# Merge of the list of partial sums: one product picks every key, one comparison makes thirteen one-hots, banks are handed over by threes; half of the first matrix group loaded in advance

## What was changed

The merge now transposes the keys (one column for each of the 26 tiles) and compares the row of tile numbers of all 91 steps with the partition's number. The product of the two, less 128 times the block, gives for every step the column of keys that it needs. One comparison of 128x1664 numbers then makes the thirteen one-hots of a round, with no tile registers on VectorE. It is issued ahead of the adds of the round before. TensorE hands over and takes banks by threes: a product waits for the adds of the three steps that used its bank, not for a whole round. In the second layer, the upper half of the first matrix group is loaded before the last two pieces are stored, and only the lower half is loaded behind them.

```diff
@@ -296,7 +296,9 @@
         MS = (MR + 1) * MERGES
         merge_i = prod[0:1, 512:512 + 2 * MS + LG].bitcast(I32)
         merge_f = prod[:, 0:4 * MS + LG]
-        assert 4 * MS + LG <= 512
+        assert 4 * MS + LG <= 512 and 3 * G8 + LG + P + MS <= STEPS * ROWW
+        keyfT = rows[0:LG, 3 * G8 + LG:3 * G8 + LG + P]
+        chosen = rows[0:LG, 3 * G8 + LG + P:3 * G8 + LG + P + MS]
         mtile_i, mblk_i = merge_i[:, 0:MS], merge_i[:, MS:2 * MS]
         mlast_i = merge_i[:, 2 * MS:2 * MS + LG - 1]
         mstep_f, mtile_f, mblk_f = (merge_f[0:1, j * MS:(j + 1) * MS] for j in range(3))
@@ -570,6 +572,10 @@
                     signal_pairs(steps[4 * u:4 * u + 1])
                     store_windows(2 * i + u, u)
                     signal_pairs(steps[4 * u + 1:4 * u + 4])
+            lower = PAIRS // 2 * WC
+            for u in range(2):
+                sp.wait_ge(sem(f"adj_stored{u}"), 16 * (PAIRS // STRIDE // 2 + 1) + 1)
+            sp.dma_start(adj_s[0][:, lower:2 * lower], adj_d[:, lower:2 * lower]).then_inc(sem("adj_loaded0"), 16)
             steps = load_counts(SP_, finished_i[:, NV // 2 - 4:NV // 2], 1, ARING + ASTEPS)
             signal_pairs(steps[0:1])
             store_windows(NV // STRIDE - 2, 0)
@@ -582,7 +588,7 @@
             def load_adjacency(g, u):
                 sp.dma_start(adj_s[u], adj_d[:, bass.ds(g * (PAIRS * WC), PAIRS * WC)]).then_inc(sem(f"adj_loaded{u}"), 16)
 
-            load_adjacency(0, 0)
+            sp.dma_start(adj_s[0][:, 0:lower], adj_d[:, 0:lower]).then_inc(sem("adj_loaded0"), 16)
             sp.wait_ge(sem("x1_split"), NB // EC)
             load_adjacency(1, 1)
             with sp.Fori(0, AGROUPS // 2 - 1) as i:
@@ -1158,14 +1164,19 @@
                 last = turn(bank[0][:, g * HEADS:(g + 1) * HEADS], mT[:, g * P:(g + 1) * P], ident[0:HEADS, 0:HEADS])
             last.then_inc(sem("att_turned"), 1)
             pe.wait_ge(sem("keys_made"), 3)
-            mm(bank[4][:, 0:MS], ones1, mblk_f, start=True, stop=True).then_inc(sem("att_turned"), 1)
+            mm(bank[5][0:LG, 0:MS], ones1[:, 0:LG], mtile_f, start=True, stop=True)
+            turn(bank[6][0:LG, 0:P], keyf, ident).then_inc(sem("att_turned"), 1)
+            pe.wait_ge(sem("keys_made"), 4)
+            mm(bank[4][:, 0:MS], keyfT, chosen, start=True, stop=False)
+            mm(bank[4][:, 0:MS], ones1, mblk_f, start=False, stop=True).then_inc(sem("att_turned"), 1)
             with pe.Fori(0, MR // 2) as i:
                 for par in range(2):
                     r = 2 * i + par
                     regs = load_regs(PE_, mtile_i[:, bass.ds(r * MERGES, MERGES)], LG - 1)
-                    pe.wait_ge(sem("macc_done"), MERGES * r + 1)
+                    pe.wait_ge(sem("mhot_made"), r + 1)
                     for j in range(MERGES):
-                        pe.wait_ge(sem("mhot_made"), MERGES * r + j + 1)
+                        if j % 3 == 0:
+                            pe.wait_ge(sem("macc_done"), MERGES * r + min(j + 3, MERGES) + 1)
                         mm(bank[2 + j // 3][:, j % 3 * AW:(j % 3 + 1) * AW],
                            hot[:, (par * MERGES + j) * P:(par * MERGES + j + 1) * P],
                            plist[:, bass.ds(regs[j] * ROWW, AW)], start=True, stop=True).then_inc(sem("msum_made"), 1)
@@ -1255,7 +1266,7 @@
             with pe.Fori(0, AGROUPS // 2) as i:
                 for u in range(2):
                     g = 2 * i + u
-                    pe.wait_ge(sem(f"adj_loaded{u}"), 16 * (i + 1))
+                    pe.wait_ge(sem(f"adj_loaded{u}"), 16 * (i + 2 - u))
                     pe.wait_ge(sem("agg_done"), (g + 1) * PAIRS)
                     a3 = adj_s[u].rearrange("p (w c) -> p w c", c=WC)
                     o = bank[u][:, 0:PAIRS * WIN].rearrange("p (w d) -> p w d", d=WIN)
@@ -1748,46 +1759,45 @@
             v.tensor_copy(mtile_i, mtile_f)
             then(v.tensor_tensor(mblk_f, mstep_f, mtile_f, ALU.subtract))
             v.tensor_scalar(mblk_i, mblk_f, float(NB - 1), None, ALU.min)
-            then(v.tensor_scalar(mblk_f, mblk_f, float(P), None, ALU.mult))
-            dve.sem_inc(sem("keys_made"), 1)
+            v.tensor_scalar(mblk_f, mblk_f, -float(P), None, ALU.mult)
             dve.wait_ge(sem("att_turned"), ROUNDS + 1)
             then(v.tensor_copy(keyf, bank[1][:, 0:G8:HEADS]))
+            dve.sem_inc(sem("keys_made"), 1)
             dve.wait_ge(sem("att_turned"), ROUNDS + 3)
-            then(v.tensor_copy(mbase, bank[4][:, 0:MS]))
-            dve.wait_ge(sem("att_turned"), ROUNDS + 2)
+            v.tensor_copy(keyfT, bank[6][0:LG, 0:P])
+            then(v.tensor_scalar(chosen, bank[5][0:LG, 0:MS], pcol[0:LG], None, ALU.is_equal))
             dve.sem_inc(sem("keys_made"), 1)
             then(v.tensor_copy(factor, bank[0][:, 0:G8]))
             v.tensor_tensor(pl[:, :, 0:P].rearrange("p g (h d) -> p g h d", d=DK),
                             pl[:, :, 0:P].rearrange("p g (h d) -> p g h d", d=DK),
                             g8(factor).unsqueeze(3).to_broadcast([P, LG, HEADS, DK]), ALU.mult)
             then(v.tensor_tensor(den, den, g8(factor), ALU.mult))
-            dve.sem_inc(sem("macc_done"), 1)
-
-            def merge_hot(r, par, j, tiles):
-
-                v.tensor_scalar(hot[:, (par * MERGES + j) * P:(par * MERGES + j + 1) * P], iota_f,
-                                mbase[:, bass.ds(r * MERGES + j, 1)], keyf[:, bass.ds(tiles[j], 1)],
-                                ALU.add, ALU.is_equal).then_inc(sem("mhot_made"), 1)
-
-            tiles = load_regs(DVE_, mtile_i[:, 0:MERGES], LG - 1)
-            for j in range(MERGES):
-                merge_hot(0, 0, j, tiles)
+            dve.wait_ge(sem("att_turned"), ROUNDS + 4)
+            then(v.tensor_copy(mbase, bank[4][:, 0:MS]))
+            dve.sem_inc(sem("macc_done"), MERGES + 1)
+
+            def merge_hots(r, par):
+
+                v.tensor_tensor(by_block(hot[:, par * MERGES * P:(par + 1) * MERGES * P]),
+                                iota_f.unsqueeze(1).to_broadcast([P, MERGES, P]),
+                                spread(mbase[:, bass.ds(r * MERGES, MERGES)], P), ALU.is_equal).then_inc(sem("mhot_made"), 1)
+
+            merge_hots(0, 0)
             with dve.Fori(0, MR // 2) as i:
                 for par in range(2):
                     r = 2 * i + par
+                    merge_hots(r + 1, 1 - par)
                     into = load_regs(DVE_, mblk_i[:, bass.ds(r * MERGES, MERGES)], NB - 1)
-                    tiles = load_regs(DVE_, mtile_i[:, bass.ds((r + 1) * MERGES, MERGES)], LG - 1)
                     for j in range(MERGES):
-                        dve.wait_ge(sem("macc_done"), MERGES * r + j + 1)
+                        dve.wait_ge(sem("macc_done"), MERGES * (r + 1) + j + 1)
                         if j % 3 == 0:
                             dve.wait_ge(sem("msum_made"), MERGES * r + min(j + 3, MERGES))
                         a = acc2[:, bass.ds(into[j] * AW, AW)]
                         v.tensor_tensor(a, bank[2 + j // 3][:, j % 3 * AW:(j % 3 + 1) * AW], a,
                                         ALU.add).then_inc(sem("macc_done"), 1)
-                        merge_hot(r + 1, 1 - par, j, tiles)
-
-
-            dve.wait_ge(sem("macc_done"), MR * MERGES + 1)
+
+
+            dve.wait_ge(sem("macc_done"), (MR + 1) * MERGES + 1)
             acc3, acc2_3, X3 = by_block(acc, SUMW), by_block(acc2, AW)[:, :, 0:SUMW], by_block(X)
             rd = stat[:, 8 * EC:8 * EC + EC * HEADS]
             rd3 = rd.rearrange("p (b h) -> p b h", h=HEADS)
```

## What the kernel has to compute

```python
# 206250 edges sorted by dst, 6250 nodes of 128 features, 8 heads of 16
att = (q_e * k_rot).sum(-1) * rel_pri[edge_type] / sqrt_dk
seg_max = jax.ops.segment_max(att, dst, num_segments=n)
ex = jnp.exp(att - seg_max[dst])
denom = jax.ops.segment_sum(ex, dst, num_segments=n)[dst] + 1e-16
out_e = (msg * (ex / denom)[:, :, None]).reshape(-1, out_dim)
aggr = jax.ops.segment_sum(out_e, dst, num_segments=n)
...
# then a typed linear layer, two layer norms, giving x; the second layer:
agg = jax.ops.segment_sum(x[src], dst, num_segments=N)
h = (1.0 + eps) * x + agg
h = jax.nn.relu(_batchnorm(h @ W1 + b1, g1, be1))
h = jax.nn.relu(_batchnorm(h @ W2 + b2, g2, be2))
return h + x        # and a last layer norm
```

## Where the time went without the edit

| what | value |
|---|---|
| median of 3 runs | 4132.47 us (4131.91 to 4139.54) |
| profiled execution, its own time | 4137.38 us |
| its span | 4135.6 us |
| PE busy | 3140.4 us (76%) |
| DVE busy | 3042.6 us (74%) |
| POOL busy | 1707.2 us (41%) |
| ACT busy | 1263.4 us (31%) |
| granted TensorE clock, mean | 0.865 |

### Profiler output for the unedited kernel

The page is one execution under the profiler, slowest core; times in us unless marked ns, Lnnn a source line. Parts: engine busy times, 40 slices in busy tenths (PEclk is TensorE's granted clock), DMA queues, the critical chain, the costliest instruction groups (busy, mean ns, idle before and its releaser), DMA issues.

```text
span 4135.6 us, 87200 instructions
## 1 busy us (share of the span) xinstructions
PE 3140.4 (76%) x21401; PEld 2106.9 (51%) x21402; DVE 3042.6 (74%) x10761; ACT 1263.4 (31%) x1961; POOL 1707.2 (41%) x1758
## 2 busy tenths in 40 slices
PE   5986888788888888888888863756666666599993
PEld 3754655565555556565665543234444444355551
DVE  2568887777778777777777766899999999633335
ACT  3640111111111111111111110349898888400005
POOL 3015777777777777777777744000000000000000
PEclk9997988888888887878778875669999999899996
DMA  5342333333333333333333320002222222445431
GB/s 146 124 166 80 114 111 112 111 113 111 112 112 111 112 112 112 112 111 111 111 112 112 112 65 20 0 16 116 109 116 109 116 115 110 183 207 218 191 137 31
DMA packets 169391, 465.50 MB, mean 113 GB/s; under 512 B 57047, under 2 KB 90323, under 8 KB 167074
## 3 DMA queue, kind: packets, MB, share of 16 engines
q0 software_dynamic: 82336, 223.26, 18.7%
q1 hardware_dynamic: 80734, 236.21, 14.9%
q10 hardware_dynamic: 6116, 4.21, 0.5%
HBM read 335.87 MB, written 130.13 MB: 113 GB/s over the span
## 4 chain that ended last, share of the span: by engine, by line
POOL 32%; PE 25%; DVE 22%; issue 14%; ACT 2%; DMA 2%; DVEq 2%; ACTq 1%; SPq 1%; POOLq 0%
POOL arena L627 32%; PE psum L1266 11%; DVE arena L1943 10%; PE psum L1251 3%; DVE work L1939 3%; PE psum L986 2%; PE psum L1054 1%; PE psum L990 1%; PE psum L1102 1%; DVEq L389 1%; ACT work L695 1%; DVE work L1608 1%; PE psum L1204 1%; PE psum L998 1%; DVE acc L1633 1%
## 5 line engine op out<-in xcount | busy, mean ns | idle before, releaser
L627 POOL DMA_INDIRECT arena<-kvtab,work x1664 | 1592.6, 957 | 736.0 <-issue 505.1
L695 ACT ACTIVATE work<-psum 128x784 f16<-128x784 f32 (+4 forms) x986 | 709.0, 734 | 523.0 <-PE psum L1043 331.3
L1054 PE MATMUL psum<-Qsplit,work 128*128 x5028 | 684.5, 253 | 143.7 <-DVE work L1648 81.0
L1102 PE MATMUL psum<-work 128*128 128x136 f32 x3360 | 718.9, 348 | 38.1 <-DVE acc L1633 21.7
L1251 PE MATMUL psum<-arena,work 128*128 128x392 f16 x2400 | 514.0, 347 | 276.4 <-DVE arena L1943 178.9
L1054 PEld LDWEIGHTS psum<-Qsplit,work 128*128 128x128 bf16 x5028 | 499.5, 100 | 334.9 <-issue 199.1
L1102 PEld LDWEIGHTS psum<-work 128*128 128x128 f32 x3360 | 552.7, 231 | 146.2 <-DVE acc L1633 111.9
L1943 DVE TENSOR_SCALAR arena<-arena,keyslot 128x392 f16<-128x392 f16 x2400 | 581.1, 317 | 0.0
L1251 PEld LDWEIGHTS psum<-arena,work 128*128 128x128 f16 x2400 | 319.5, 144 | 471.0 <-issue 452.9
L1633 DVE TENSOR_TENSOR acc<-psum,acc 128x136 f32 x1680 | 487.6, 290 | 92.3 <-PE psum L1102 55.7
L1648 DVE TENSOR_TENSOR work<-arena,psum 128x512 f32<-128x512 f32 x416 | 275.1, 681 | 343.6 <-DMA arena<-kvtab,work 324.0
(11 more groups left out here) (340 smaller groups left out, 2446.3 us busy)
## 6 DMA issues: line engine op xcount, KB each, us to landing
adj_d<-work SPq DMA_DIRECT2D x112, 784.0 KB, 3.3
work<-adj_d SPq DMA_DIRECT2D x8, 5488.0 KB, 16.1
arena<-adj_d SPq DMA_DIRECT2D x8, 5488.0 KB, 15.6
arena<-kvtab,work POOLq DMA_INDIRECT x1664
kvtab<-work SPq DMA_DIRECT2D x49, 512.0 KB, 2.6
list_d<-work SPq DMA_DIRECT2D x420, 4.5 KB
work<-reset_d SPq DMA_DIRECT2D x104, 64.0 KB
work<-rec_d SPq DMA_DIRECT2D x105, 56.0 KB
```

Of the source, the lines that this page charges most:

```text
L627: return pool.indirect_dma_start(to, None, table, bass.IndirectOffsetOnAxis(ap=idx, axis=0))
L695: return act.activation(to, of, ACT.Copy, **kw)
L1054: last = mm(bank[Q_BANK[q]][:, j * P:(j + 1) * P], hotT[:, t * P:(t + 1) * P], Qsplit[:, bass.ds(regs[t] * (3 * P) + part * P, P)], start= ...
L1102: mm(bank[5 + t % RING // 2][:, t % 2 * 256:t % 2 * 256 + SUMW], hot_step((u + 1) % 2, t), rows3[:, t, 0:SUMW], start=True, stop=True).the ...
```

## Timing with the edit

Change in run time: -0.55%.

| | before | after |
|---|---|---|
| median | 4132.47 us (4131.50 to 4139.54, 5 runs) | 4113.37 us (4107.39 to 4116.47, 5 runs) |
| profiled execution, its own time | 4137.38 us | 4116.47 us |
| its span | 4135.6 us | 4114.7 us |
| granted TensorE clock, mean | 0.865 | 0.869 |

The ratio of the means of the five runs is 0.9945, which is 22.7 us less, with a 95% interval of 0.9934 to 0.9956: 18 to 27 us less. The medians differ by 19.1 us.

A forecast was written before the change was run, and what follows sets the result against it. VectorE was taken to bound the merge, by serial adds and register fillings between rounds. The merge's 18 us and the half load's 7 to 8 us made about 25 us, giving 4107 us, range 4100 to 4117 us.

The forecast's parts named there:

- The adds are serial on VectorE, and idle while registers are filled; two fillings become one.: Merge: VectorE bounds it with serial adds; its sequencer fills 26 registers between rounds, and 13 take 2.94 us.
- The first add comes 5 us sooner after the rescaling.: Start of the merge: first add at about 2512.2 us, 5 us sooner, with 1.2 us for added product and transpose.
- Adds with nothing between them start 0.44 us apart, the gaps are 3.3 us, and the merge is 18 us shorter.: Merge: six rounds of 5.7 us and five gaps of 3.3 us make 51 us, ending near 2563.5 us.
- The new comparison of 1,664 columns takes 1.8 us and hides under the filling.: Merge, once a round: 1.8 us at the rescaling's rate; all but the first two hide under the remaining filling.
- Half of the 15.92 us load, moved ahead, saves 7 to 8 us.: Second layer's first matrix group: half its load, moved beside stores that leave the queue idle, saves 7 to 8 us.
- The products behind the load keep the gain.: Matrix products after the first group's load: bound by TensorE, so the 7 to 8 us gain stays.

## Looking back

### Why the prediction was right, and where one term was not

The forecast was 4107 us, 25 us less, within 4100 to 4117 us; the kernel took 4113.37 us, 19.1 us less by the medians, 18 to 27 us less by the ratio.

The main cause of the shorter time is that VectorE no longer loads the tile numbers of a round into registers between rounds. Such a load stops VectorE's sequencer, and with it the adds. The merge had thirteen of them, nine of about 2.95 us and four of about 1.1 us, 31 us in all; the changed kernel has six, four of 2.95 us and two of 1.1 us, 14 us in all. The merge, from the rescaling of the list to its end, went from 78.5 to 58.3 us. With thirteen separate comparisons and no tile registers it took 58.8 us; with the same comparisons and the tile registers put back and used it took 78.4 us, and that kernel's time was that of the kernel before (ratio 0.9998, 0.9988 to 1.0008). The seven loads that went took 17 us by themselves; when they were put back the merge took 19.6 us more, and what makes up the difference no run tells apart.

Step by step:

- *The adds are serial on VectorE, and idle while registers are filled; two fillings become one.* Right, and shown by those two kernels. The Trainium skill, "Runtime: NRT & Kernel Launch", section "Instruction fetch mechanics", puts a register load from HBM at about 200 ns a register. An estimate by that page is 2.6 us for thirteen. The numbers loaded here lie in an on-chip buffer, and the traces have 2.95 us for most loads and 1.1 us for some: near the estimate for most only.
- *The first add comes 5 us sooner after the rescaling.* It was 8.4 us behind the rescaling's start instead of 13.9 us: 5.5 us. The added product and transpose cost 0.3 us ahead of the rescaling and the copy of the result 0.4 us behind it, where 1.2 us had been allowed.
- *Adds with nothing between them start 0.44 us apart, the gaps are 3.3 us, and the merge is 18 us shorter.* The adds were mostly 0.46 us apart; the five gaps were 1.7 to 3.8 us, 2.8 us on average, as two of the six loads left took 1.1 us, where the forecast had 2.94 us for every load. The merge was 20.2 us shorter behind the rescaling's start and 19.9 us net.
- *The new comparison of 1,664 columns takes 1.8 us and hides under the filling.* It took 1.88 us, and hid except in the two gaps with the short load. The other parts of the merge's change added little: with TensorE waiting for whole rounds again the merge took 58.7 us, 0.5 us more.
- *Half of the 15.92 us load, moved ahead, saves 7 to 8 us.* This is the step that failed: from the first split of x to the first product the trace gives 3.2 us less than before, and 2.9 us less than with the load put back in one piece. Half of that kernel's load of 15.6 us is 7.8 us; three things took the rest. First, half a load is not half the time: the lower half took 8.8 us to land, 1.0 us more than 7.8 us. Second, the early half was still in flight when the last two stores of the matrix were issued. They took 9.0 and 4.5 us to land instead of 3.3 us, and the load behind them was issued 1.2 us later, counted from the first split, than in the kernel with one load. The Trainium skill, "DMA: Bandwidth & Descriptors", section "Issuing engines are not separate DMA queues", says that DMAs started by the scalar, sync or gpsimd engine run on the same 16 DMA engines and interleave there; by that rule transfers that overlap last longer, and the trace agrees. Load and stores come from one queue here, so whether shared engines or the order in that queue held the stores is not shown. Third, and the most, the load was not the only thing that TensorE waited for. VectorE's leave to use the banks comes only behind its last split of x. In the kernel before, that split was handed to the engine at 3580.8 us, 3.3 us ahead of the first product at 3584.1 us. In the changed kernel the load landed at 3560.6 us, but the leave came 2.9 us behind it and the product started at 3563.5 us; a product that waits for the load starts 0.25 us behind its landing, so this took 2.6 to 2.7 us. With the leave given ahead of the splits the product started 1.8 us sooner, counted from the first split, and waited for the load again; in that kernel the last store took 5.2 us, and the load was issued 0.7 us later.
- *The products behind the load keep the gain.* Right: 551.5 us before and 551.2 us after, from the first product to the end.

That the time lies so near the forecast is in part luck, since the two misses partly cancel: 2 us more in the merge, 4 to 5 us less at the load, which makes 23.1 us by the marks of the traces where 25 us were forecast. The means of the five runs are 22.7 us apart. The rest, down to the 19.1 us of the medians, is smaller than the spread of the attention layer, whose code is the same in all these kernels and behind which the merge's first scan started at marks from 2463.6 to 2477.3 us.

### What to carry to other kernels

Where an engine runs short dependent operations at addresses from registers, look at what its sequencer does between rounds: a register load stops the operations behind it. Here putting seven such loads back cost 19.6 us, while batching the comparisons gave 0.6 us and the earlier hand-over of banks 0.5 us. Data that only selects an operand can, as here, be picked once for all rounds by a product, and then needs no register. Before a load is shortened, look for the second-last release of the same wait, here 3.3 us ahead of the end of the wait in the trace of the kernel before: the gain ended there. A leave that stands behind unrelated work in program order can be moved ahead of it, as the 1.8 us show. And a load moved ahead may delay what it was moved past, here two stores by 5.7 and 1.2 us.

### What the runs showed of the hardware that was not expected

The load of thirteen registers took either 1.10 to 1.13 us or 2.94 to 2.97 us, with nothing in between, and the same rounds were the quick ones in each trace looked at. Counted from the start of the tile numbers in the buffer (52 bytes a round, with the block numbers 364 bytes behind the tile numbers), all four quick loads of the kernel before start at a multiple of 16 bytes (0, 208, 416, 624), and none of the nine slow ones does; for the six loads left after the change it is 416 and 624 again. TensorE's six loads of the tile numbers fit too: those at bytes 0 and 208 took 1.11 and 1.12 us, the four others 3.10 to 3.12 us. No run moved the numbers in the buffer, so that the alignment is the cause is a reading, not shown.
